# One attention kernel on one core: three by-key PSUM banks in turn, the sums a group earlier, and divided lists in the closing stage

## The chip, the core and the metric

One core of a Trainium2 chip runs the whole kernel. The metric is the device time of one execution in microseconds; the median of three runs is compared. The engines are TensorE (PE in the profile, with its weight loads as PEld), VectorE (DVE), ScalarE (ACT), GpSimd (POOL) and SyncE (SP), which here only starts DMAs. They run side by side, each through its own instructions in order, and wait for each other on semaphores.

## What is computed

A token-mixing layer (linear attention with a 1024x1024 mask), then softmax attention with a relative position bias, then a feed-forward layer with 8 experts of which each row uses 2. The batch is 4, the rows 1024, the width 64. The part in which the change lies:

```python
attn = einsum('bnhd,bmhd->bhnm', q * scale, k)           # 4 batches x 8 heads = 32 heads
attn = softmax(attn + rpb_table[rel_idx], axis=-1)       # 1024 x 1024 per head
out = einsum('bhnm,bmhd->bnhd', attn, v)                 # dh = 8
h = h + out @ proj_w + proj_b
xn = layernorm(h) * gamma + beta
top_vals, top_idx = top_k(xn @ Wr + br, 2)
w_full = one_hot(top_idx) weighted by softmax(top_vals)
for e in range(8):
    y += (gelu(xn @ W1[e] + b1[e]) @ W2[e] + b2[e]) * w_full[..., e]
h = h + y
```

## The kernel before

**Heads.** The 32 heads (`G`) are worked on in 8 groups of 4 (`RING`); `g` is the head, `u` its place in the group, `it` the group. A head has 8 steps (`s`, `NT`), each for 128 rows. Every score is computed twice, once in each layout. *By query* (`scores_by_query`, L1393; two matmuls of 128x512 into banks 0 to 3) it is needed for the row maxima: VectorE reduces 128x1024 scores to 128x1 per step (L929; L932 and L933 for step 0), two heads ahead of the head whose probabilities are computed. GpSimd splits the eight maxima of a head into three bf16 parts (L643 to L646), VectorE transposes them (L943) and SyncE sends them as rows into the operands of the by-key matmuls (`maxima` to `q_ring`, 16 DMAs, `send_max_rows`). *By key* (`scores_by_key`, L1472, two matmuls of 128x512, j = 0 and 1; in step 7 three more of 128x128 for the corner, L1476) the score comes out with the maximum already subtracted, transposed as the product with the values needs it. ScalarE takes the exponential of each half (L803) into `probs`, and TensorE multiplies with the values (`values`, L1487, four matmuls of 32x256), two steps behind, into bank 7. Once per head ScalarE copies bank 7 out (L792, after the first half of step 2), and the first values matmul of the head waits for that.

The matmuls of the two layouts each use one half of the rows of the array (j = 0 the lower, j = 1 the upper), so two neighbours on different halves can run together.

Per step TensorE's order is: the by-key half (s, 1), then the half (s+1, 0), then values of step s-2, then the two by-query halves (in step 2 these first). Ahead of (s, 1) it waits for both exponentials of the step before. The banks of the by-key halves are

```python
def key_bank(s, j):
    return S2A + (2 if j else s % 2)       # S2A = 4
```

so every half j = 1 goes to bank 6, and the halves j = 0 alternate between 4 and 5.

**Sums.** The values matmul also gives the row sums of the probabilities. They go out with the output, are read again (`load_sums`), inverted by VectorE (`invert_sums`, L1059, 128x64 per batch), stored (`store_inverse`), read in the layout of the output (`load_inverse`) and multiplied by GpSimd (`scale_attention`, L660). For batches 0 to 2 the loads go out at the start of the last group (u = 0), the reciprocals stand at its head u = 0, step 5, and the inverse sums are loaded at u = 1.

**Last group.** Beside its heads TensorE does `project_attention` (L1503) for batches 0 to 2, `turn_norm` (L1527) and `logits` (L1538) of batch 0, `turn_logits` (L1550) of batch 0; VectorE's chain of residual (L1067, L1069), mean and variance (L899 to L909), normalized rows (L917) and the choice of the experts follows for batch 0. GpSimd gives the power (L603) in between.

**Closing stage.** 32 units `k` (batch `k // 8`, expert `k % 8`): TensorE `up` (L1636), `spread` of the weights (L1649) and `down` (L1662, bias L1659); ScalarE gelu (L822); VectorE the multiply by the weights (L1225). Between units stand the pieces of the next batches (norm, logits, choice, weights) as tables `WITHIN` on each engine, by unit number. `route_parts` splits the weights into three bf16 parts (four operations of 128x64, on VectorE), and TensorE's `turn_weights` turns them.

The order of all this is written out by hand on each engine; TensorE and ScalarE go through groups 1 to 6 in a loop of one group.

## Time and profile before

| | |
|---|---|
| time, median of 3 runs (lowest to highest) | 543.24 us (541.85 to 543.96) |
| the profiled execution | 541.1 us, its span 539.3 us |
| mean granted TensorE clock in it | 0.973 |
| TensorE busy | 507.7 us, 94% of the span |
| VectorE busy | 449.2 us, 83% |
| ScalarE busy | 360.6 us, 67% |
| GpSimd busy | 100.8 us, 19% |

The span is from the first to the last instruction of the profiled execution. In it the token-mixing layer and the projections run until about 140 us, the heads until about 440 us (beside them, from about 407 us, the preparation of the closing stage), and the closing 32 units to the end. Busy shares are of each engine's own instructions. The granted clock is a share of TensorE's full clock.

### The profile page before, as it was taken

To read this page: it belongs to the slowest core of one execution; us is meant where nothing else is said; L and a number is where in the kernel's file an instruction comes from. 1 tells how busy PE (TensorE), PEld (TensorE's weight loads), DVE (VectorE), ACT (ScalarE), POOL (GpSimd) and SP (SyncE) were. 2 spreads that over 40 slices of the span, in tenths; PEclk is the share of its full clock that TensorE was granted. 3 is DMA by queue.
4 is the path that set the end of the run, shared out by engine and by line. 5 is a ranking of instruction groups with operands and counts; after the bars stand their busy time and mean duration, and the time that the engine had idled before them with its cause. 6 is when DMAs were issued, how large, how long until landed. Compare 5 with 4: busy or idle time off the path is not lost. (4 is left out here: it accounts for less than half of the span.)

```text
span 539.3 us, 13018 instructions
## 1 busy us (share of the span) xinstructions
PE 507.7 (94%) x4152; PEld 170.0 (32%) x4156; DVE 449.2 (83%) x625; ACT 360.6 (67%) x643; POOL 100.8 (19%) x229
## 2 busy tenths in 40 slices
PE   7999898678999999999999999999999799999996
PEld 6233333221333333333333333333332332242221
DVE  3548687967999999999999999999999676787753
ACT  2011222456899999999999999999998666536452
POOL 9731013134010010101101011010111511211100
PEclk9999999965999999999999999999999989999999
DMA  7930269483233232332323323232342101000000
GB/s 269 243 82 2 59 203 257 131 242 117 58 93 82 70 90 74 89 82 72 88 68 92 79 78 85 66 94 77 82 133 73 39 12 46 10 19 2 19 21 19
DMA packets 53185, 47.39 MB, mean 88 GB/s; under 512 B 26298, under 2 KB 41123, under 8 KB 53155
## 3 DMA queue, kind: packets, MB, share of 16 engines
q1 hardware_dynamic: 53154, 47.00, 31.9%
q8 instruction: 18, 0.29, 0.2%
q14 instruction: 13, 0.10, 0.1%
HBM read 30.80 MB, written 16.70 MB: 88 GB/s over the span
## 5 line engine op out<-in xcount | busy, mean ns | idle before, releaser
L803 ACT ACTIVATE probs<-ps 128x512 f32<-128x512 f32 x512 | 278.7, 598 | 35.0 <-PE ps L1472 22.9
L929 DVE TENSOR_REDUCE nmax<-ps 128x1 f32<-128x1024 f32 x210 | 242.6, 1214 | 4.6 <-PE ps L1393 4.3
L1487 PE MATMUL ps<-probs,v_ring 128*32 128x256 f32 x2048 | 164.9, 395 | 0.3 <-ACT o_t L792 0.3
L1472 PE MATMUL ps<-q_ring,k_ring 51*128 51x512 bf16 x512 | 102.2, 386 | 2.9 <-ACT probs L803 2.0
L1393 PE MATMUL ps<-k_ring,q_ring 48*128 48x512 bf16 x480 | 95.1, 390 | 0.3
L1487 PEld LDWEIGHTS ps<-probs,v_ring 128*32 128x32 f32 x2048 | 40.6, 108 | 61.9 <-issue 34.5
L1225 DVE TENSOR_TENSOR probs<-probs,ps 128x1024 f32<-128x1024 f32 x32 | 39.0, 1220 | 20.0 <-PE ps L1649 13.7
L822 ACT ACTIVATE probs<-ps,wide_w 128x1024 f32<-128x1024 f32 x32 | 35.0, 1112 | 27.9 <-PE ps L1636 26.4
L1393 PEld LDWEIGHTS ps<-k_ring,q_ring 48*128 48x128 bf16 x480 | 23.2, 93 | 95.2 <-issue 65.2
L954 DVE SCALAR_TENSOR_TENSOR gated<-ps,v_s,gamma_sb 128x1024 f32<-128x1024 f32 x32 | 40.7, 1281 | 14.1 <-PE ps L1315 13.6
L643 POOL TENSOR_TENSOR max_p<-nmax,zeros 128x8 bf16<-128x8 f32 x32 | 6.4, 200 | 245.5 <-DVE nmax L929 232.0
L1472 PEld LDWEIGHTS ps<-q_ring,k_ring 51*128 51x128 bf16 x512 | 30.6, 94 | 48.0 <-issue 23.4
L1326 PE MATMUL ps<-gated,v_s 128*64 128x512 f32 x128 | 34.5, 617 | 7.0 <-DVE gated L954 6.2
L1636 PE MATMUL ps<-gamma_sb,up_w 64*128 64x512 f32 x128 | 36.7, 640 | 0.5 <-DVE gamma_sb L1188 0.5
L1315 PE MATMUL ps<-x_rows,k_t 64*128 64x512 f32 x128 | 35.9, 639 | 0.0
L932 DVE TENSOR_REDUCE nmax<-ps 128x1 f32<-128x896 f32 x32 | 34.9, 1090 | 0.4 <-PE ps L1445 0.3
L1662 PE MATMUL ps<-probs,wide_w 128*64 128x512 f32 x128 | 34.5, 618 | 0.4 <-DVE probs L1225 0.4
L603 POOL TENSOR_TENSOR rstd<-vare,half_pow 128x8 f32<-128x8 f32 x8 | 13.2, 1647 | 77.6 <-DVE vare L909 77.6
L703 ACT ACTIVATE k_t<-ps,w_fold 128x1024 f32<-128x1024 f32 x4 | 4.5, 1113 | 31.4 <-PE ps L1286 31.4
L1315 PEld LDWEIGHTS ps<-x_rows,k_t 64*128 64x128 f32 x128 | 9.7, 184 | 24.9 <-issue 21.6
L1636 PEld LDWEIGHTS ps<-gamma_sb,up_w 64*128 64x128 f32 x128 | 10.1, 185 | 16.9 <-ACT probs L822 13.9
L1326 PEld LDWEIGHTS ps<-gated,v_s 128*64 128x64 f32 x128 | 6.5, 135 | 24.9 <-DVE gated L954 12.7
(177 smaller groups left out, 406.3 us busy)
## 6 DMA issues: line engine op xcount, KB each, us to landing
k_ring<-qk_parts SPq DMA_DIRECT2D x64, 96.0 KB, 2.4
q_ring<-qk_parts SPq DMA_DIRECT2D x64, 96.0 KB, 2.4
gamma_sb<-gamma_t SPq DMA_DIRECT2D x4, 1024.0 KB, 10.3
v_padded<-v_pad SPq DMA_DIRECT2D x4, 1024.0 KB, 5.6
v_ring<-v_padded SPq DMA_DIRECT2D x32, 128.0 KB, 3.2
outputs<-o_t SPq DMA_DIRECT2D x32, 128.0 KB
qk_parts<-qk_h SPq DMA_DIRECT2D x8, 384.0 KB, 4.7
x_ring<-bias_parts SPq DMA_DIRECT2D x32, 96.0 KB, 3.0
```

The lines of the kernel that those rows point to most:

```text
L803: A.activation(probs[:, s % 4, HALF * j:HALF * (j + 1)], ps[:, key_bank(s, j), :], ACT.Exp).then_inc(exp_done[j], 1)
L822: A.activation(hid[:, k % 2, :], ps[:, bank:bank + 2, :].rearrange("p a n -> p (a n)"), ACT.Gelu, bias=b1_s[:, e:e + 1]).then_inc(gelu_don ...
L929: V.tensor_reduce(nmax[:, par, s:s + 1], scores, AX, ALU.max, negate=True).then_inc(s1_reduced[s % 2], 1)
L932: V.tensor_reduce(nmax[:, par, 0:1], scores[:, 0:T - P], AX, ALU.max, negate=True)
L954: V.scalar_tensor_tensor(out=gated[:, s % 2, :], in0=ps[:, 2 * (s % 2):2 * (s % 2) + 2, :].rearrange("p a n -> p (a n)"), scalar=v_s[:, b ...
L1225: V.tensor_tensor(hid_w[:, k % 2, :], hid[:, k % 2, :], ps[:, 4:6, :].rearrange("p a n -> p (a n)"), ALU.mult).then_inc(hid_scaled, 1)
L1315: last = mm(ps[:, 2 * (s % 2) + j, :], k_t[rows, b % 2, P * s:P * (s + 1)], x_half(b, j), start=True, stop=True)
L1326: last = mm(ps[D * j:D * (j + 1), 4, :], v_s[:, b % 2, s, 0:D], gated[:, s % 2, HALF * j:HALF * (j + 1)], start=(s == 0), stop=(s == NT - 1))
L1393: return mm(ps[:, bank + j, :], q_ring[rows, u, P * s:P * (s + 1)], k_ring[rows, u, HALF * j:HALF * (j + 1)], start=True, stop=True)
L1472: last = mm(ps[:, key_bank(s, j), :], k_ring[rows, u, P * s:P * (s + 1)], q_ring[rows, u, HALF * j:HALF * (j + 1)], start=True, stop=not c ...
L1487: last = mm(ps[VC * j:VC * (j + 1), PVB, 0:2 * P], v_ring[:, u, m, :], probs[:, m % 4, 2 * P * j:2 * P * (j + 1)], start=(m == 0), stop=(m ...
L1636: last = mm(ps[:, bank + j, :], up_w[rows, HID * e:HID * (e + 1)], xf[rows, b, :], start=True, stop=True)
```

## The change

- `key_bank` takes the half's number over all heads (16 per head) modulo 3, so the by-key halves of both kinds go through banks 4, 5, 6 in turn.
- TensorE waits ahead of each by-key half for one exponential, not for two ahead of the pair, and the two by-query halves of a step stand between the by-key halves (s, 1) and (s+1, 0); lower half first. The values matmuls follow the pair in each step.
- Because the bank of a head depends on its number modulo 3, the loops of TensorE and ScalarE hold three groups (twelve heads) and are gone through twice.
- `load_sums`, the reciprocals and `store_inverse` move into the second last group (SyncE at u = 2 and 3, VectorE at u = 3, step 3); the inverse sums of batches 0 and 1 are loaded at u = 0 of the last group, batch 2's at u = 1. The loops of SyncE and VectorE are a group or two shorter for it.
- In the closing stage VectorE's pieces are cut into smaller ones and divided over more units; `w_top2` falls away (the weights are multiplied by the inverse sum at the end, one operation fewer). `route_parts` of batches 1 to 3 is done by GpSimd; the affine copy of the normalized rows of batch 1 goes from ScalarE to VectorE, and `logits(1)` goes ahead of unit 0. The tables of TensorE and ScalarE and some of their waits are rewritten to match.

The core of the diff:

```diff
-        def key_bank(s, j):
-            return S2A + (2 if j else s % 2)
+        def key_bank(head, s, j):
+            return S2A + (NT * 2 * head + 2 * s + j) % 3
...
-                    if last and u == 0:
+                    if inverting and u == 2:
                         for i in range(2):
                             sp.wait_ge(o_stored[i], 16 * (G - NH) // 2 + 1)
                         for b in range(B - 1):
                             load_sums(b)
-                    if last and u == 1:
...
+                    if inverting and u == RING - 1:
                         for b in range(B - 1):
                             store_inverse(b)
+                    if last and u == 0:
+                        for b in range(B - 2):
+                            load_inverse(b)
                     if last and u == 1:
-                        for b in range(1, B - 1):
-                            load_inverse(b)
+                        load_inverse(B - 2)
...
-            with sp.Fori(1, G // RING - 1) as it:
+            with sp.Fori(1, G // RING - 2) as it:
                 attend_sp(it, False, False)
+            attend_sp(G // RING - 2, False, False, True)
...
+                step(1, gp.tensor_tensor(p0, full, zero, ALU.add))
+                step(2, gp.tensor_tensor(rest, full, p0, ALU.subtract))
+                step(3, gp.tensor_tensor(p1, rest, zero, ALU.add))
+                gp.tensor_tensor(p2, rest, p1, ALU.subtract).then_inc(w_split, 1)
...
+            route_parts(1)
...
+            route_parts(2)
...
+            exp_gap(3)
+            route_parts(3)
...
-            with act.Fori(1, G // RING - 1) as it:
-                attend_act(it, False, False)
-            attend_act(G // RING - 1, False, True)
+            attend_act(0, 0, True, False)
+            with act.Fori(1, G // RING - 1, 3) as it:
+                for n in range(3):
+                    attend_act(it + n, 1 + n, False, False)
+            attend_act(G // RING - 1, G // RING - 1, False, True)
...
+                        if inverting and (u, s) == (RING - 1, 3):
                             for b in range(B - 1):
                                 invert_sums(b)
...
-            with dve.Fori(1, G // RING - 1, 2) as it:
+            with dve.Fori(1, G // RING - 3, 2) as it:
                 attend_dve(it, 1, False, False)
                 attend_dve(it + 1, 0, False, False)
+            attend_dve(G // RING - 3, 1, False, False)
+            attend_dve(G // RING - 2, 0, False, False, True)
             attend_dve(G // RING - 1, 1, False, True)
...
-                step(V.tensor_tensor(tiles_e(hot1, h), tiles_e(hot1, h), over_e(w_top1, h), ALU.mult))
-                step(V.tensor_tensor(tiles_e(hot2, h), tiles_e(hot2, h), over_e(w_top2, h), ALU.mult))
+                step(V.tensor_tensor(tiles_e(hot2, h), tiles_e(hot2, h), over_e(e_gap, h), ALU.mult))
                 step(V.tensor_tensor(tiles_e(w_full, h), tiles_e(hot1, h), tiles_e(hot2, h), ALU.add))
+                last = V.tensor_tensor(tiles_e(w_full, h), tiles_e(w_full, h), over_e(w_top1, h), ALU.mult)
+                if h:
+                    last.then_inc(w_full_ready, 1)
+                else:
+                    step(last)
...
-                               (weights_copy, 0)):
+                               (center, 2), (logits_bias, 0), (first_top, 0), (rank_top, 0), (first_pick, 0), (scale, 1),
+                               (without_first, 0), (second_value, 0), (second_top, 0), (rank_top, 0), (second_pick, 0),
+                               (norm_affine, 1), (inverse_sum, 0), (all_weights, 0), (route_parts, 0),
+                               (weights_copy, 0), (variance, 2)):
...
+            def whole_residual(b):
+                residual(b, 0)
+            WITHIN = {0: [(scale, 2), (logits_bias, 1)],
+                      1: [(first_top, 1), (invert_sums, 3)],
+                      2: [(rank_top, 1), (first_pick, 1), (without_first, 1)],
...
+                      6: [(first_top, 2), (rank_top, 2)],
+                      7: [(first_pick, 2), (without_first, 2)],
+                      8: [(second_value, 2), (second_top, 2), (rank_top, 2)],
+                      9: [(add_residual, 3)],
+                      10: [(center_mean, 3)],
+                      11: [(center_rest, 3)],
+                      12: [(whole_residual, 0)],
+                      13: [(second_pick, 2), (inverse_sum, 2), (all_weights, 2)],
+                      14: [(variance, 3)],
+                      15: [(scale, 3)],
+                      18: [(logits_bias, 3), (first_top, 3), (rank_top, 3)],
+                      19: [(first_pick, 3), (without_first, 3), (second_value, 3)],
+                      20: [(second_top, 3), (rank_top, 3), (second_pick, 3)],
+                      21: [(inverse_sum, 3), (all_weights, 3)],
+                      25: [(whole_residual, 1)],
+                      27: [(whole_residual, 2)]}
...
-                if k > E and k % E == 2:
-                    residual(k // E - 1, 0)
...
+                if h == 1:
+                    pe.wait_ge(lg_read, 3)
...
-                        if s == NT - 1 and not end:
-                            pe.wait_ge(max_rows[v % 2][0], it * (2 * N_MAX_ROWS) + ((u + 1) // 2 + 1) * N_MAX_ROWS)
                         if s == 0:
...
-                        for j in range(2):
-                            pe.wait_ge(exp_done[j], g * NT + (s + 1))
-                        scores_by_key(s, u, 1)
-                        if s + 1 < NT:
-                            scores_by_key(s + 1, u, 0)
-                        elif not end:
-                            scores_by_key(0, v, 0)
+                        pe.wait_ge(exp_done[0], g * NT + (s + 1))
+                        scores_by_key(head, s, u, 1)
...
+                        def next_by_key():
+                            pe.wait_ge(exp_done[1], g * NT + (s + 1))
+                            if s + 1 < NT:
...
+                                scores_by_key(head + 1, 0, v, 0)
+                        if ahead:
+                            scores_lower(g + 2, s, (u + 2) % RING)
+                            scores_upper(g + 2, s, (u + 2) % RING)
+                        next_by_key()
...
+                        if s >= 2:
                             values(it, g, s - 2, u)
-                        if ahead:
-                            scores_upper(g + 2, s, (u + 2) % RING)
...
-                        if s == 2:
-                            values(it, g, 0, u)
...
-            with pe.Fori(1, G // RING - 1) as it:
-                attend_pe(it, False, False)
-            attend_pe(G // RING - 1, False, True)
...
+            attend_pe(0, 0, True, False)
+            with pe.Fori(1, G // RING - 1, 3) as it:
+                for n in range(3):
+                    attend_pe(it + n, 1 + n, False, False)
+            attend_pe(G // RING - 1, G // RING - 1, False, True)
...
-            WITHIN = {0: (logits, 1), 2: (turn_logits, 1), 4: (turn_norm, 2), 5: (logits, 2), E - 1: (turn_weights, 1),
-                      E: (project_attention, 3), E + 1: (finish, 0), E + 3: (turn_logits, 2), E + 4: (turn_norm, 3),
-                      E + 5: (logits, 3), 2 * E - 1: (turn_weights, 2), 2 * E: (turn_logits, 3), 2 * E + 1: (finish, 1),
-                      2 * E + 4: (turn_weights, 3), 3 * E + 1: (finish, 2)}
...
+            WITHIN = {0: (turn_logits, 1), 1: (turn_norm, 2), 2: (logits, 2), 3: (turn_logits, 2), E - 1: (turn_weights, 1),
+                      E: (project_attention, 3), E + 2: (finish, 0), 2 * E - 1: (turn_weights, 2), 2 * E: (turn_norm, 3),
+                      2 * E + 1: (logits, 3), 2 * E + 2: (turn_logits, 3), 3 * E - 1: (turn_weights, 3),
+                      3 * E: (finish, 1), 3 * E + 2: (finish, 2)}
...
             up(0)
+            logits(1)
             turn_weights(0)
```

**TensorE, ordinary steps of a head in the first group.** The rows are matmuls in program order: `q_ring,k_ring` are by-key halves, `k_ring,q_ring` by-query halves, `probs,v_ring` the values. Before:

```order
L1487 MATMUL ps<-probs,v_ring 32x256 [waits exp_done1,exp_done0]
L1487 MATMUL ps<-probs,v_ring 32x256 x3
L1393 MATMUL ps<-k_ring,q_ring 128x512 [waits s1_reduced0]
L1393 MATMUL ps<-k_ring,q_ring 128x512
L1472 MATMUL ps<-q_ring,k_ring 128x512 [waits exp_done1,exp_done0]
L1472 MATMUL ps<-q_ring,k_ring 128x512
```

After (by-key now L1537, by-query L1458, values L1552):

```order
L1552 MATMUL ps<-probs,v_ring 32x256 [waits exp_done1,exp_done0]
L1552 MATMUL ps<-probs,v_ring 32x256 x3
L1537 MATMUL ps<-q_ring,k_ring 128x512 [waits exp_done0]
L1458 MATMUL ps<-k_ring,q_ring 128x512 [waits s1_reduced0]
L1458 MATMUL ps<-k_ring,q_ring 128x512
L1537 MATMUL ps<-q_ring,k_ring 128x512 [waits exp_done1]
```

The by-query halves moved from behind the values to between the by-key halves, and the wait for `exp_done1` from ahead of the first by-key half to ahead of the second.

**VectorE, where the sums are inverted.** L929 and L932 are the row maxima (after: L959, L962), L943 is the transpose (L973). Before, at the head of the last group:

```order
L932 TENSOR_REDUCE nmax<-ps 128x1 [waits s1_ready,max_split]
L933 ISA k_t,corner_max<-ps,k_t 128x128
L933 ISA corner_max 128x1
L943 STREAM_TRANSPOSE max_t<-max_p 128x32 [waits max_rows1_1,max_rows1_0,max_split]
L929 TENSOR_REDUCE nmax<-ps 128x1 [waits s1_ready] x5
L1059 RECIPROCAL inverse<-sums 128x64 [waits sums_loaded0] x3
```

After, in the last head of the second last group:

```order
L962 TENSOR_REDUCE nmax<-ps 128x1 [waits s1_ready,max_split]
L963 ISA k_t,corner_max<-ps,k_t 128x128
L963 ISA corner_max 128x1
L973 STREAM_TRANSPOSE max_t<-max_p 128x32 [waits max_rows0_1,max_rows0_0,max_split]
L959 TENSOR_REDUCE nmax<-ps 128x1 [waits s1_ready] x3
L1089 RECIPROCAL inverse<-sums 128x64 [waits sums_loaded0] x3
L959 TENSOR_REDUCE nmax<-ps 128x1 [waits s1_ready] x4
```

The three reciprocals moved one head ahead and stand behind step 3 of the maxima.

**VectorE in the closing stage, around unit 8.** L1225 (after: L1292) is the multiply of a unit; what stands between two of them is that unit's list. Before:

```order
L1225 TENSOR_TENSOR probs<-probs,ps 128x1024 [waits down_done,spread_done,gelu_done] x2
L1069 TENSOR_TENSOR h_all<-h_all,ps 128x512 [waits h_biased,proj_done]
L899 TENSOR_REDUCE mean<-h_all 128x8 [waits res_seq]
L900 TENSOR_SCALAR nmean<-mean 128x8 [waits norm_seq]
L901 TENSOR_TENSOR xc<-h_all,nmean 128x512 [waits norm_seq]
L1225 TENSOR_TENSOR probs<-probs,ps 128x1024 [waits down_done,spread_done,gelu_done]
```

After:

```order
L1292 TENSOR_TENSOR probs<-probs,ps 128x1024 [waits spread_done,down_done,gelu_done,route_seq]
L1099 TENSOR_TENSOR h_all<-h_all,ps 128x512 [waits h_biased,proj_done]
L1292 TENSOR_TENSOR probs<-probs,ps 128x1024 [waits down_done,spread_done,gelu_done]
L921 TENSOR_REDUCE mean<-h_all 128x8 [waits res_seq]
L922 TENSOR_SCALAR nmean<-mean 128x8 [waits norm_seq]
L1292 TENSOR_TENSOR probs<-probs,ps 128x1024 [waits spread_done,down_done,gelu_done,norm_seq]
L927 TENSOR_TENSOR xc<-h_all,nmean 128x512
```

The four operations that stood behind one multiply stand behind three.

## Rows read from the trace of the kernel before

**Rows 1.** Stretches: length, busy (count) of PE, PEld, DVE, ACT, POOL; clock, DMA share, GB/s

```profile
200.00:240.00 40.00, 39.98 (x414) 12.71 (x410) 39.31 (x46) 36.89 (x71) 4.33 (x20) 1.00 0.31 80
...
432.00:435.00 3.00, 3.00 (x16) 1.08 (x18) 1.99 (x4) 1.08 (x2) 0.28 (x1) 0.50 0.02 5
```

**Rows 2.** Timeline of TensorE, 300 to 322 us: start, length, engine, line, operation

```profile
302.07 0.39 PE L1472 MATMUL ps<-q_ring,k_ring 51*128 51x512 bf16 x2
...
303.22 0.39 PE L1472 MATMUL ps<-q_ring,k_ring 51*128 51x512 bf16 x2
...
305.06 0.64 PE L1487 MATMUL ps<-probs,v_ring 128*32 128x256 f32 x8
...
309.43 0.34 PE L1476 MATMUL ps<-flip_b,x_ring 128*128 128x128 bf16 x3
309.70 0.64 PE L1487 MATMUL ps<-probs,v_ring 128*32 128x256 f32 x8
310.27 0.39 PE L1393 MATMUL ps<-k_ring,q_ring 48*128 48x512 bf16 x2
...
310.81 0.64 PE L1487 MATMUL ps<-probs,v_ring 128*32 128x256 f32 x8
```

**Rows 3.** Timeline of ScalarE in the same head, three short windows

```profile
302.48 1.09 ACT L803 ACTIVATE probs<-ps 128x512 f32<-128x512 f32 x2
...
303.63 0.60 ACT L803 ACTIVATE probs<-ps 128x512 f32<-128x512 f32 x1
...
304.60 0.39 ACT L792 ACTIVATE o_t<-ps 128x256 f32<-128x256 f32 x1
```

**Rows 4.** Timeline of VectorE over the heads, and its waits, 160 to 420 us

```profile
140.16 1.09 DVE L932 TENSOR_REDUCE nmax<-ps 128x1 f32<-128x896 f32 x1
...
169.06 1.09 DVE L932 TENSOR_REDUCE nmax<-ps 128x1 f32<-128x896 f32 x1
...
265.05 1.09 DVE L932 TENSOR_REDUCE nmax<-ps 128x1 f32<-128x896 f32 x1
...
266.35 0.21 DVE L943 STREAM_TRANSPOSE max_t<-max_p 128x32 bf16<-128x32 bf16 x1
266.48 5.71 DVE L929 TENSOR_REDUCE nmax<-ps 128x1 f32<-128x1024 f32 x5
...
389.66 1.09 DVE L932 TENSOR_REDUCE nmax<-ps 128x1 f32<-128x896 f32 x1
...
410.06 1.09 DVE L932 TENSOR_REDUCE nmax<-ps 128x1 f32<-128x896 f32 x1
...
DVE max_t L943 <- POOL max_p L646: 2.8, 17, 0.2
```

**Rows 5.** Timeline of VectorE and TensorE where the sums are inverted

```profile
406.34 1.37 DVE L1059 RECIPROCAL inverse<-sums 128x64 f32<-128x64 f32 x3
...
407.50 0.39 PE L1472 MATMUL ps<-q_ring,k_ring 51*128 51x512 bf16 x2 [0.92 <-DMA q_ring<-maxima]
```

**Rows 6.** Timeline of TensorE and VectorE in the last group

```profile
420.36 1.11 PE L1503 MATMUL ps<-wide_w,ao_all 64*128 64x64 f32 x16
...
424.04 0.21 DVE L943 STREAM_TRANSPOSE max_t<-max_p 128x32 bf16<-128x32 bf16 x1 [4.32 <-POOL max_p L646]
424.18 0.65 DVE L1067 TENSOR_TENSOR h_all<-h_all,ps 128x512 f32<-128x512 f32 x1
...
431.88 1.12 PE L1527 MATMUL ps<-ident,hn 128*128 128x128 f32 x4 [3.36 <-DVE hn L917]
```

**Rows 7.** Waits, 446 to 540 us: total, times, longest

```profile
PE ps L1649 <- DVE probs L1225: 0.6, 2, 0.4
```

**Rows 8.** Timeline of GpSimd, two operations of different size

```profile
421.31 1.27 POOL L660 TENSOR_TENSOR ao_all<-ao_all,x_rows 128x512 f32<-128x512 f32 x1 [0.42 <-DMA x_rows<-inverse_sums]
...
422.97 0.20 POOL L643 TENSOR_TENSOR max_p<-nmax,zeros 128x8 bf16<-128x8 f32 x1
```

**Rows 9.** DMA queues, 130 to 210 us: packets, MB, share of 16 engines

```profile
q8 instruction: 7, 0.11, 0.6%
```

More of the change, by code:

```diff
@@ L792, in output_copy, with attend_act @@
                 A.activation(o_t[:, v % 2, :], ps[:, PVB, 0:2 * P], ACT.Copy).then_inc(o_copied[v], 1)
-            def attend_act(it, first, last):
+            def attend_act(it, group, first, last):
                 for u in range(RING):
@@ L1085, in norm_affine, with attend_dve @@
                 V.tensor_scalar(xf[:, b, :], ps[:, 1, :], gam_c, bet_c, ALU.mult, ALU.add).then_inc(xf_ready, 1)
-            def attend_dve(it, odd, first, last):
+            def attend_dve(it, odd, first, last, inverting=False):
                 for u in range(RING):
@@ L1475, in scores_by_key @@
                     for i in range(PARTS):
-                        last = mm(ps[:, key_bank(s, j), 0:P], x_ring[:, u, i, :], flip_b[:, :], start=False,
+                        last = mm(ps[:, key_bank(head, s, j), 0:P], x_ring[:, u, i, :], flip_b[:, :], start=False,
                                   stop=(i == PARTS - 1))
@@ L1571, in _, with attend_pe @@
                       (3, 1): [(turn_logits, 0)], (3, 4): [(turn_norm, 1)]}
-            def attend_pe(it, first, last):
+            def attend_pe(it, group, first, last):
                 for u in range(RING):
-                    g = it * RING + u
+                    g, head = it * RING + u, group * RING + u
                     ahead = not (last and u >= RING - 2)
```

126 lines of the change are left out of this document (69 added, 57 removed).

## The prediction

> **What bounds the kernel now.** I read the table of stretches first. Between 200 and 240 us TensorE is busy all of 40 us, VectorE 39.3 and ScalarE 36.9 [rows 1]: three engines near their ends, so the shares don't say which one paces a head. The starts do. In a head's ordinary step the two by-key matmuls (L1472) begin at 302.07 and 303.22, 1.15 us apart [rows 2]. ScalarE's exponential of the second half of step s starts 0.41 us after them (302.48, 303.63) and takes 0.60 [rows 3]; it ends at 303.08, and the next by-key matmuls start 0.14 later. 0.41 + 0.60 + 0.14 is the 1.15. That is a loop through one PSUM bank: every second half is written to bank 6, which has to be read before the next one may come. TensorE alone needs less: in the step behind the corner matmuls, whose banks had long been read, the values matmuls start at 309.70 and 310.81, 1.11 apart [rows 2].
>
> VectorE is the next limit. A head's row 0 starts at 265.05 and its transpose at 266.35, 1.30 later; five row maxima take 5.71, of which the last is 1.21, so one comes each 1.13 [rows 4]. A head asks 1.30 + 0.13 + 7 x 1.13 = 9.34 us of it. In 17 of the 24 heads from 170 to 391 us the transpose waits for GpSimd's parts of the maxima, 2.8 us in all, 0.16 each [rows 4], which is 0.11 per head on average: 9.45. Measured are 9.59 (169.06 to 389.66, 23 heads) and 9.63 in the three before [rows 4].
>
> After the heads a chain bounds the kernel: GpSimd scales three batches of attention output when the inverse sums land and only then splits the last maxima; VectorE waits 4.32 us for that, starts the residual at 424.18, and TensorE stands 3.36 us until the first normalized rows come [rows 6]. The closing 32 units are packed on TensorE but for 0.6 us in two waits [rows 7].
>
> **The change part by part.**
>
> *Three banks in turn.* Half n of the by-key scores takes bank n mod 3, and each half waits for the exponential three halves back, not for both of the step before. The loop of 1.15 per step is gone: the second half's matmul now needs an exponential that started about one step earlier. What is late next? TensorE: 8 x 1.11 + 0.27 for the corner (309.43 to 309.70 [rows 2]) + one wait for the output copy. That copy's way is: exponential 0.41 after the matmul of step 1, the next one 0.49 later (302.48 + 1.09 - 0.60 [rows 3] is the second one's start), the copy about 0.48 later, 0.39 long [rows 3], 0.07 to TensorE (304.99 to 305.06 [rows 2]): 1.84. TensorE by itself would be there after 1.11 + 0.54 (310.27 to 310.81 [rows 2]) = 1.65, so it waits 0.19: 9.34 per head. VectorE: 9.45. So VectorE paces the head: 9.59 to 9.45 in 23 heads is **-3.1 us**, and 9.63 to 9.45 in three **-0.5 us**. Bounds: 9.34, if no transpose waits (-5.6 and -0.9); 9.59, if another wait keeps the period (0).
>
> *A step's by-query halves now stand between its two by-key matmuls.* Four matmuls on alternating row halves as before, equally many waits; those for ScalarE move from before a pair to before each single one. I take 0, since a wait that is over costs nothing where it stood before. If it does cost, see the third rival.
>
> *Loops of twelve heads instead of four* on TensorE and ScalarE, gone through twice. Taken as 0 here: the return of the loop costs nothing visible in before.
>
> *Sums in the second last group.* The nine loads go out 19 us earlier but in the same place of a head, so that head's maxima again come late: in before TensorE stood until 407.50, 0.92 us, for the landing of that head's maxima, and VectorE's three reciprocals (406.34, 1.37 long, 1.28 of it added) lay in that stand [rows 5]. Now the reciprocals come a head later, at step 3, where VectorE has no slack. Before, the two heads with both took 410.06 - 389.66 = 20.40 [rows 4]; now 2 x 9.45 + 1.28 + 0.9 = 21.1: **+0.7 us**. Bounds -0.2 (the loads no longer late) to +1.3.
>
> *The last group.* Inverse sums are there one head earlier, so GpSimd has scaled all three batches before the last row maximum, and the transpose can follow it after some 1.4 us, at about 421.1. Then the projection on TensorE is last: it starts at 420.36 and runs 1.11 [rows 6]; the residual starts at 421.5 in place of 424.18: **-2.7 us** for the chain. TensorE stands about 1 us then in place of 3.36. In before the granted clock was 0.50 from 432 to 435 us, at the end of that stand, with TensorE busy all 3.0 us [rows 1]: that is the lower level, 1.2 GHz, and the work is some 1.4 us longer than at 2.4. I take it that the shorter stand leaves the clock at 2.4 GHz: **-1.4 us**. Bounds: 0 and -1.4 for the clock; up to -0.6 more where single waits of TensorE for exponentials (0.2 each) go too. The second batch's affine copy moves from ScalarE into VectorE's routing chain (0.7 us, with 2 us of TensorE's work behind it as cover) and its logits ahead of the first unit: moved, not added.
>
> *Closing lists.* VectorE's pieces are cut so that each unit carries about 1 us beside its multiply; the multiply with its pieces no longer overruns the unit. That ends the two waits: **-0.6 us** [rows 7], bounds 0 and -1.4. Parts on GpSimd: four operations of 128x64 per batch. Nearest rows: 0.20 us for 128x8 and 1.27 for 128x512 [rows 8]; linear between them 0.33, with 0.08 between two, 1.6 us a batch. TensorE turns the weights two units (4.6 us) after VectorE's last piece, so this is hidden up to about 1 us per operation, below the upper row even.
>
> **Sum.** -3.1 - 0.5 + 0.7 - 2.7 - 1.4 - 0.6 = -7.6. The profiled execution took 541.1 us (span 539.3), so 533.5 for one like it. The median of the three runs was 543.24; the forecast for the median is **535.6 us**.
>
> **A rule weighed.** In before 7 packets of 16 KB of instructions were fetched between 130 and 210 us, 0.6% of 16 engines over 80 us, so 1.1 us each [rows 9]; none shows later while the loop returns. The Trainium skill (Runtime: NRT & Kernel Launch, section Instruction fetch mechanics) says that TensorE holds 128 KiB of instructions, 2048 of them, and that a branch to code that isn't held stalls until it is fetched. By that rule a loop of four heads fits and one of twelve (an estimate from the page: some 2900) doesn't.
>
> **The rivals.**
> 1. *The return of the long loop waits for its code.* It would do so once on TensorE, 1.1 us for one packet [rows 9] and perhaps as much again for ScalarE's: +1.1 to +2.2, so 536.7 to 537.8. For it: three times the code, and all packets fell in the first passage. Against: that first passage ran at the same period as later ones.
> 2. *The heads keep their period and the clock drops again.* VectorE then waits for rows that the copy's wait (1.84) or a late parts chain delays, and TensorE's first stand, though short, still ends in the lower clock. Then 0 - 0 + 0.7 - 2.7 + 0 - 0 = -2.0: 541.2. For it: VectorE, GpSimd's chain and the copy lie within 0.15 us of each other. Against: each alone is below 9.45.
> 3. *Slower: single waits break the pairs.* Two matmuls on different row halves start together now (0.39 us for two of 0.39). If the wait inside a pair makes the second late each time, a step grows. TensorE has (9.45 - 9.34) / 8 = 0.014 us per step to spare, and the forecast gain is used up at 7.6 / (27 x 8) + 0.014 = 0.05. At 0.1 per step it is 27 x (0.8 - 0.11) = +18.6, so 554. Against: a wait that is over shows no cost between two matmuls of before (row pairs with and without one keep the same distances).
>
> **How the numbers follow.** Forecast 0.46, rival 1 0.22, rival 2 0.18, rival 3 0.10, a larger gain (no transpose waits, 531 to 533) 0.04. The forecast's own range runs from 530.5 (9.34 per head, all bounds good) to 540.5. The range of 8 in 10, 531 to 543.5, adds rivals 1 and 2 and leaves out rival 3 and the far ends. A measurement tells some 0.5%, 2.7 us, from no change. Faster by more: forecast, rival 1, the larger gain and a fifth of rival 2, 0.75; within: the rest of rival 2, 0.14; slower: 0.11.
>
> **What would show each step.** Heads of 9.45 with VectorE idle only before transposes; TensorE idle a little before by-query matmuls, with VectorE as releaser (rival 2: idle on the copy; rival 3: by-key and by-query matmuls of a pair starting apart, heads over 9.6). A longer head near the middle, at the loop's return (rival 1). One head with 1 us of waiting for maxima rows and the next with the reciprocals, near 380 us, none near 407. The residual at the end of the projection, a stand of about 1 us, clock 1.00 there. No wait of TensorE for the multiply in the closing units, GpSimd's parts near 0.3 us each. The forecast is wrong if the one-bank loop isn't what sets 1.15: then the period stays though no exponential is waited for.

## The result, and the profile after the change

| | median (lowest to highest) | runs | ratio to before, 95% interval |
|---|---|---|---|
| before | 543.41 us (540.96 to 545.14) | 18 | |
| changed | 539.55 us (536.38 to 543.15) | 18 | 0.9931 (0.9911 to 0.9950) |

The change makes the kernel 0.7% faster: 3.8 us, where 7.6 were forecast. The time lies in the stated range; the size of the gain is half. The profiled execution took 537.7 us, its span is 535.9 (before: 541.1 and 539.3).

**Heads.** Timeline of VectorE in the changed kernel (L962 is the row maximum that opens a head, as L932 in [rows 4]):

```profile
139.45 1.09 DVE L962 TENSOR_REDUCE nmax<-ps 128x1 f32<-128x896 f32 x1
...
167.43 1.08 DVE L962 TENSOR_REDUCE nmax<-ps 128x1 f32<-128x896 f32 x1
...
262.17 1.08 DVE L962 TENSOR_REDUCE nmax<-ps 128x1 f32<-128x896 f32 x1
271.50 1.08 DVE L962 TENSOR_REDUCE nmax<-ps 128x1 f32<-128x896 f32 x1
284.96 1.09 DVE L962 TENSOR_REDUCE nmax<-ps 128x1 f32<-128x896 f32 x1 [3.87 <-PE ps L1458]
295.95 1.08 DVE L962 TENSOR_REDUCE nmax<-ps 128x1 f32<-128x896 f32 x1
...
380.34 1.09 DVE L962 TENSOR_REDUCE nmax<-ps 128x1 f32<-128x896 f32 x1
```

Three heads from 139.45 take 9.33 each, eleven from 167.43 take 9.46, nine from 295.95 take 9.38; before 9.63 and 9.59. Between them stand two heads of 13.46 and 10.99 us: 24.45, where two of before take 19.17. That is 5.3 us against before, and about 5.5 against two heads of 9.46. The head in front of all these is shorter too, 11.60 in place of 12.49, which is to be seen in VectorE's timeline of the changed kernel and of the kernel before:

```profile
127.85 1.08 DVE L962 TENSOR_REDUCE nmax<-ps 128x1 f32<-128x896 f32 x1
```

```profile
127.67 1.09 DVE L932 TENSOR_REDUCE nmax<-ps 128x1 f32<-128x896 f32 x1
```

Back to the two long heads. At this place TensorE and ScalarE return to the head of their loops. Timeline of TensorE there, then of ScalarE:

```profile
279.67 0.64 PE L1552 MATMUL ps<-probs,v_ring 128*32 128x256 f32 x8
283.89 0.60 PE L1537 MATMUL ps<-q_ring,k_ring 51*128 51x512 bf16 x1 [3.59 <-ACT probs L826]
...
285.99 0.60 PE L1537 MATMUL ps<-q_ring,k_ring 51*128 51x512 bf16 x1
...
287.97 0.60 PE L1537 MATMUL ps<-q_ring,k_ring 51*128 51x512 bf16 x1
...
289.46 0.39 PE L1537 MATMUL ps<-q_ring,k_ring 51*128 51x512 bf16 x1
```

```profile
283.00 0.60 ACT L826 ACTIVATE probs<-ps 128x512 f32<-128x512 f32 x1 [2.85 <-issue]
```

And the stretches there (columns as in [rows 1]), with the instruction queue from 250 to 300 us:

```profile
280.00:284.00 4.00, 0.41 (x9) 0.10 (x1) 1.09 (x1) 0.75 (x2) 0.80 (x4) 0.75 0.32 82
284.00:289.00 5.00, 5.00 (x32) 0.91 (x35) 2.65 (x6) 3.00 (x6) 0.28 (x1) 0.52 0.19 44
```

```profile
q8 instruction: 6, 0.10, 0.9%
q14 instruction: 3, 0.02, 0.2%
```

TensorE stands 3.59 us, behind an exponential that ScalarE has all data for and issues 2.85 us late. Then TensorE runs at the lower of its two clocks, 1.2 GHz (0.52 granted on average from 284 to 289 us): the three steps from 283.89 to 289.46 take 5.57 us in place of 3.3, 2.2 more. Stand and clock together are 5.8 us, of which 5.5 show in the length of the two heads. Blocks of instructions are still fetched at this time, and to the end of the heads; in the kernel before none came from 220 to 400 us.

**Sums and the last group.** VectorE and TensorE, with the stretch behind the first transposes:

```profile
401.46 1.08 DVE L962 TENSOR_REDUCE nmax<-ps 128x1 f32<-128x896 f32 x1
...
410.78 1.08 DVE L962 TENSOR_REDUCE nmax<-ps 128x1 f32<-128x896 f32 x1
...
421.75 0.21 DVE L973 STREAM_TRANSPOSE max_t<-max_p 128x32 bf16<-128x32 bf16 x1 [1.53 <-POOL max_p L649]
422.49 0.69 DVE L1097 TENSOR_TENSOR h_all<-h_all,ps 128x512 f32<-128x512 f32 x1 [0.53 <-PE ps L1568]
```

```profile
389.42 0.37 PE L1537 MATMUL ps<-q_ring,k_ring 51*128 51x512 bf16 x1 [0.96 <-DMA q_ring<-maxima]
...
421.33 1.11 PE L1568 MATMUL ps<-wide_w,ao_all 64*128 64x64 f32 x16
...
430.23 0.66 PE L1592 MATMUL ps<-ident,hn 128*128 128x128 f32 x4 [0.93 <-DVE hn L947]
```

```profile
430.00:440.00 10.00, 9.48 (x88) 3.38 (x88) 8.75 (x24) 7.24 (x16) 2.67 (x2) 1.00 0.05 16
```

The two heads with late maxima and reciprocals take 401.46 - 380.34 = 21.12. From the last row maximum's head to the first residual it is 422.49 - 410.78 = 11.71 us, before 424.18 - 410.06 = 14.12 [rows 4, 6]: 2.4 less. The residual now waits for the projection. TensorE's stand is 0.93 in place of 3.36, and the clock stays at 1.00.

**Closing.** Waits from 444 to 536 us, and GpSimd's parts:

```profile
PE ps L1717 <- DVE probs L1292: 0.5, 2, 0.4
PE ps L1730 <- DVE probs L1292: 0.4, 1, 0.4
```

```profile
462.72 0.29 POOL L688 TENSOR_TENSOR w_p<-w_full,zeros 128x64 bf16<-128x64 f32 x1 [3.24 <-DVE w_full L1219]
463.10 0.31 POOL L689 TENSOR_TENSOR w_rest<-w_full,w_p 128x64 f32<-128x64 f32 x1
```

The two waits of `spread` (L1717) for the multiply are still there. The one of `down` (L1730) was there before as well (0.4 us, at L1662). From residual to end it is 535.9 - 422.49 = 113.4 us, before 115.1: 1.7 less.

### The profile page after: what moved, and what is told of

It is laid out like the page before. It is cut to its first block, busy times and chain, and to the rows that moved or that the text cites. A ratio compares the mean times of both kernels' runs of the same rounds, so it can differ in the third digit from the quotient of the medians.

```text
span 535.9 us, 12636 instructions
## 1 busy us (share of the span) xinstructions
PE 501.2 (94%) x4152; PEld 150.8 (28%) x4156; DVE 443.4 (83%) x610; ACT 361.4 (67%) x642; POOL 104.3 (19%) x241
## 4 chain that ended last, share of the span: by engine, by line
PE 68%; ACT 10%; DVE 9%; issue 8%; DMA 1%; POOL 1%; ACTq 1%; SPq 0%; DVEq 0%; POOLq 0%
PE ps L1552 19%; PE ps L1537 12%; ACT probs L826 7%; PE ps L1458 6%; PE ps L1704 6%; PE ps L1730 6%; PE ps L1391 4%; PE ps L1380 4%; DVE gated L984 2%; ACT o_t L815 2%; PE ps L1541 2%; PE ps L1717 1%; DVE qk_rest L1024 1%; DVE nmax L959 1%; PE ps L1605 1%
## 5 line engine op out<-in xcount | busy, mean ns | idle before, releaser
L959 DVE TENSOR_REDUCE nmax<-ps 128x1 f32<-128x1024 f32 x210 | 240.1, 1212 | 3.3 <-PE ps L1458 3.1
L1552 PE MATMUL ps<-probs,v_ring 128*32 128x256 f32 x2048 | 165.4, 396 | 3.6 <-ACT o_t L815 0.2
L1537 PE MATMUL ps<-q_ring,k_ring 51*128 51x512 bf16 x512 | 159.5, 390 | 4.5 <-ACT probs L826 3.6
L1458 PE MATMUL ps<-k_ring,q_ring 48*128 48x512 bf16 x480 | 144.8, 390 | 0.7 <-DVE nmax L959 0.7
L1552 PEld LDWEIGHTS ps<-probs,v_ring 128*32 128x32 f32 x2048 | 40.6, 108 | 103.3 <-ACT probs L826 73.7
L1537 PEld LDWEIGHTS ps<-q_ring,k_ring 51*128 51x128 bf16 x512 | 32.0, 95 | 112.1 <-issue 100.5
L1292 DVE TENSOR_TENSOR probs<-probs,ps 128x1024 f32<-128x1024 f32 x32 | 39.1, 1220 | 24.9 <-PE ps L1717 22.9
L962 DVE TENSOR_REDUCE nmax<-ps 128x1 f32<-128x896 f32 x32 | 34.7, 1084 | 5.5 <-PE ps L1458 3.9
L1730 PE MATMUL ps<-probs,wide_w 128*64 128x512 f32 x128 | 34.5, 618 | 0.4 <-DVE probs L1292 0.4
L1458 PEld LDWEIGHTS ps<-k_ring,q_ring 48*128 48x128 bf16 x480 | 25.3, 94 | 1.9 <-DVE nmax L959 1.0
L815 ACT ACTIVATE o_t<-ps 128x256 f32<-128x256 f32 x32 | 12.6, 393 | 1.3 <-PE ps L1552 1.3
```

Of the source, the lines that this page charges most:

```text
L959: V.tensor_reduce(nmax[:, par, s:s + 1], scores, AX, ALU.max, negate=True).then_inc(s1_reduced[s % 2], 1)
L1292: V.tensor_tensor(hid_w[:, k % 2, :], hid[:, k % 2, :], ps[:, 4:6, :].rearrange("p a n -> p (a n)"), ALU.mult).then_inc(hid_scaled, 1)
L1458: return mm(ps[:, bank + j, :], q_ring[rows, u, P * s:P * (s + 1)], k_ring[rows, u, HALF * j:HALF * (j + 1)], start=True, stop=True)
L1537: last = mm(ps[:, key_bank(head, s, j), :], k_ring[rows, u, P * s:P * (s + 1)], q_ring[rows, u, HALF * j:HALF * (j + 1)], start=True, stop ...
L1552: last = mm(ps[VC * j:VC * (j + 1), PVB, 0:2 * P], v_ring[:, u, m, :], probs[:, m % 4, 2 * P * j:2 * P * (j + 1)], start=(m == 0), stop=(m ...
L1730: last = mm(ps[D * j:D * (j + 1), 6, :], w2_s[:, e, :], hid_w[:, k % 2, HALF * j:HALF * (j + 1)], start=False, stop=(e == E - 1))
```

## The experiments

r1 to r4, r5 to r8 and r9 to r11 ran on one chip each, beside the kernel before, whose median there was 543.5 to 543.9 us. Where kernels of different groups are compared, the difference by the ratios stands beside that of the medians.

### Is it the loop's return?

**r1: no loop** on TensorE and ScalarE.

```diff
-            with pe.Fori(1, G // RING - 1, 3) as it:
-                for n in range(3):
-                    attend_pe(it + n, 1 + n, False, False)
+            for group in range(1, G // RING - 1):
+                attend_pe(group, group, False, False)
```

(the same for ScalarE)

> The changed kernel, but TensorE and ScalarE go through groups 1 to 6 without a loop. Theory A (the loop's return waits for code: in the changed kernel the two heads at it take 13.46 + 10.99 us where others take 9.33 to 9.53): both are 9.3 to 9.5, no stand near 280 us, clock 1.00 there, and the whole is 5.5 us shorter: 534 us, a ratio of 0.983 to before. Rival B (code has to be fetched anyway, and the stand comes from the amount of it, wherever it is): stands appear at other places, 538 to 542 us.

534.42 us, ratio 0.9841 (0.9817 to 0.9866). The two heads at the place of the return take 9.50 and 9.52, and the clock there is 1.00. VectorE's timeline, and the stretch:

```profile
272.65 1.08 DVE L961 TENSOR_REDUCE nmax<-ps 128x1 f32<-128x896 f32 x1
...
282.15 1.08 DVE L961 TENSOR_REDUCE nmax<-ps 128x1 f32<-128x896 f32 x1
...
291.67 1.08 DVE L961 TENSOR_REDUCE nmax<-ps 128x1 f32<-128x896 f32 x1
```

```profile
270.00:290.00 20.00, 19.75 (x213) 5.35 (x213) 19.60 (x24) 18.76 (x36) 2.17 (x10) 1.00 0.31 78
```

Theory A holds. The return costs 539.55 - 534.42 = 5.1 us between the medians, 4.9 by the ratios. One head, from 253.02 us, takes 10.26 in this version, with TensorE standing 0.51 us for an exponential; why is open.

**r2: ScalarE alone without the loop; r3: TensorE alone.** The same edit on one engine.

> The changed kernel, but only ScalarE without the loop; TensorE keeps its loop of twelve heads. If ScalarE's code alone was late (its row says 2.85 us of issue ahead of an exponential at 283.00, and TensorE stands on that exponential): as without both loops, 534 us. If TensorE's code is late too, behind ScalarE's: a stand of 1 to 4 us remains near 280 us, with TensorE's own issue in the waits, 535.5 to 539 us.

539.15 us, ratio 0.9916 (0.9894 to 0.9937). TensorE's timeline at the return:

```profile
287.61 0.60 PE L1536 MATMUL ps<-q_ring,k_ring 51*128 51x512 bf16 x1 [4.19 <-issue]
```

> The changed kernel, but only TensorE without the loop; ScalarE keeps it. If ScalarE's code alone was late: nothing changes, 539.5 us and a stand of 3.6 us near 280 us. If TensorE's code was the late one: 534 us and no stand.

537.14 us, ratio 0.9883 (0.9845 to 0.9921). ScalarE's timeline at the return, then TensorE's:

```profile
282.83 2.55 ACT L826 ACTIVATE probs<-ps 128x512 f32<-128x512 f32 x5 [2.35 <-issue]
```

```profile
283.48 0.39 PE L1537 MATMUL ps<-q_ring,k_ring 51*128 51x512 bf16 x1 [1.74 <-ACT probs L826]
```

For r2 the second case came true, just above the range it gave; for r3 neither did, it lies between, and its six times spread from 533.89 to 541.78. Each engine is late by itself: TensorE's return makes it stand 4.2 us, ScalarE's makes ScalarE stand 2.35 us and TensorE, behind it, 1.7. In the changed kernel the two latenesses run side by side, so of the 5.1 us ScalarE's loop gives back 0.4 when it alone is taken out, and TensorE's 2.4. With TensorE's loop alone two heads take 25.3 us, with ScalarE's alone one takes 12.95. That TensorE was late in the changed kernel too, where the row names ScalarE as the releaser, is concluded from r2; no row of the changed kernel shows it.

**r10: loops of eight heads** in three passes (on the version r4, below, whose banks allow any length).

```diff
-            with pe.Fori(1, G // RING - 1) as it:
-                attend_pe(it, 0, False, False)
+            with pe.Fori(1, G // RING - 1, 2) as it:
+                for n in range(2):
+                    attend_pe(it + n, 0, False, False)
```

> The version with short loops, but two groups (eight heads) to a pass, three passes. Theory A (a loop that is longer than what an engine holds of instructions waits at its return, one that is shorter doesn't; in the changed kernel's twelve heads the trace has 2660 instructions of TensorE and 501 of ScalarE, registers not counted, so eight heads are some 1770 and 334; four heads, 890 and 167, return without a stand). By the Trainium skill (Runtime: NRT & Kernel Launch, Instruction fetch mechanics: 2048 instructions for TensorE, 512 for the others, in blocks of 256) eight heads are held on both, twelve on TensorE not, and on ScalarE about not: no stand, 535.3 us, heads of 9.50. Rival B: any return to code older than the last blocks stalls: two stands of 4 to 6 us in all parts, 545 us.

547.63 us, ratio 1.0056 (1.0031 to 1.0082), 12.4 us more than r4 with four heads (11.0 by the ratios). TensorE's timeline at the first return, and the stretch behind it:

```profile
248.34 0.58 PE L1537 MATMUL ps<-q_ring,k_ring 51*128 51x512 bf16 x1 [3.12 <-issue]
```

```profile
248.00:254.00 6.00, 5.66 (x36) 1.09 (x36) 3.17 (x6) 3.58 (x7) 0.28 (x1) 0.50 0.18 44
```

TensorE's waits from 200 to 430 us have both returns in one row:

```profile
PE ps L1537 <- issue: 6.4, 2, 3.3
```

Two stands of 3.1 and 3.3 us, each with a lower clock behind it (0.50 from 248 to 254 us, 0.72 on average from 331 to 337); the pairs of heads there take 25.75 and 24.17 us in place of 19.0. The expected case of no stand failed, and rival B happened, at some 12 us. Both stands are TensorE's own issue: about 1770 recorded instructions (two thirds of the 2660 of twelve heads, weight loads and register and semaphore operations among them) return late, about 890 don't. The Trainium skill (Runtime: NRT & Kernel Launch, section Instruction fetch mechanics) says that a branch to code outside what is held stalls until it is fetched; the stands agree. Its 2048 instructions for TensorE, taken as the longest loop that returns without a stand, were my estimate from the page, and the measurement decides against that use of them. Where between four and eight heads the bound lies was not tried.

### Banks or order?

**r4: loops of four heads**, with banks that repeat every head.

```diff
-            return S2A + (NT * 2 * head + 2 * s + j) % 3
+            return S2A + (1 if (s, j) == (NT - 1, 1) else (2 * s + j) % 3)
...
                         pe.wait_ge(exp_done[0], g * NT + (s + 1))
+                        if s in (0, NT - 1):
+                            pe.wait_ge(exp_done[1], g * NT + (s + 1))
```

> The changed kernel with loops of one group of four heads on TensorE and ScalarE, as before the change. Banks are (2s + j) mod 3 within a head, except that the last half (step 7, j = 1) takes bank 5, so two halves of 16 reuse a bank at distance two, and TensorE waits for the newer exponential there. Theory A: no stand at the return; each of the two places costs at most 0.04 us (1.15 for 1.11, one of them hidden behind the corner), 26 heads: +1 us at most on the unrolled version, 534.5 to 535.5 us, heads of 9.34 to 9.54. Rival: distance two anywhere gives back the period of before, 9.59 a head: 537 to 538 us.

535.27 us, ratio 0.9854 (0.9834 to 0.9874), no stand at a return. The loop is gone through six times here, and no block of instructions comes on q8 from 220 to 400 us. So it is not the branch that costs, but the length of what it goes back over. VectorE's timeline:

```profile
169.53 1.09 DVE L961 TENSOR_REDUCE nmax<-ps 128x1 f32<-128x896 f32 x1
...
378.70 1.09 DVE L961 TENSOR_REDUCE nmax<-ps 128x1 f32<-128x896 f32 x1
```

The 22 heads between take 9.51 each, 0.05 more than without loops (r1: 9.46, with its one long head): the two places at distance two cost about what theory A said.

**r5: the banks of before in the new order**, loops of four heads.

```diff
-            return S2A + (NT * 2 * head + 2 * s + j) % 3
+            return S2A + (2 if j else s % 2)
...
-                        pe.wait_ge(exp_done[0], g * NT + (s + 1))
+                        for j in range(2):
+                            pe.wait_ge(exp_done[j], g * NT + (s + 1))
```

> The changed kernel with the banks of before (every half j = 1 in bank 6), both exponentials waited for ahead of (s, 1), and loops of four heads; the by-query halves stay between the by-key halves. Theory A (the way from a by-key matmul through the exponential of its bank to the next by-key matmul of that bank, 0.41 + 0.60 + 0.14 = 1.15 us, sets the step of before): heads of 9.59 us again, though the order is the new one; without the loop's return of 5.3 us that is 534.4 + 26 x 0.17 = 538.8 us. Rival B (the place of the by-query halves made the gain): heads stay at 9.34 to 9.5, 535 us.

544.38 us, ratio 1.0013 (0.9990 to 1.0036). Timeline of VectorE:

```profile
180.43 1.09 DVE L961 TENSOR_REDUCE nmax<-ps 128x1 f32<-128x896 f32 x1
190.25 1.09 DVE L961 TENSOR_REDUCE nmax<-ps 128x1 f32<-128x896 f32 x1
```

Heads of 9.82, longer than the 9.59 of before: without the banks the new order costs 0.23 a head, so theory A's 9.59 and 538.8 us were missed. TensorE's timeline shows where:

```profile
239.96 0.39 PE L1536 MATMUL ps<-q_ring,k_ring 51*128 51x512 bf16 x1
239.97 0.60 PE L1457 MATMUL ps<-k_ring,q_ring 48*128 48x512 bf16 x2
...
241.13 0.37 PE L1536 MATMUL ps<-q_ring,k_ring 51*128 51x512 bf16 x1
241.24 0.48 PE L1457 MATMUL ps<-k_ring,q_ring 48*128 48x512 bf16 x2
...
242.38 0.38 PE L1536 MATMUL ps<-q_ring,k_ring 51*128 51x512 bf16 x1
```

Steps alternate. Where the by-query half starts together with the by-key half (239.96) the next step comes 1.17 us later, near the 1.15 of the loop through one bank. Where it starts 0.11 us behind (241.13), the next comes after 1.25. That late start inside a pair is the sign that the third rival named; what causes it here is not shown. The direction is theory A's: against r4, which differs in banks and waits only, the old banks cost 0.31 a head and 9.1 us between the medians (8.6 by the ratios).

**r6: the new banks in the order of before** (by-key halves next to each other, by-query halves behind the values).

```diff
-                        if ahead:
-                            scores_lower(g + 2, s, (u + 2) % RING)
-                            scores_upper(g + 2, s, (u + 2) % RING)
                         next_by_key()
...
+                        if ahead:
+                            pe.wait_ge(s1_reduced[s % 2], (g + 2) * (NT // 2) + s // 2)
+                            scores_by_query(g + 2, s, (u + 2) % RING, 1)
+                            scores_by_query(g + 2, s, (u + 2) % RING, 0).then_inc(s1_ready, 1)
```

> The version with short loops (three banks but for the last half of a head) with the by-query halves behind the values matmuls, as before the change, and the by-key halves next to each other, each behind its own exponential. Theory A: the banks make the gain, heads of 9.4 to 9.5, 535.3 us. Rival B (the place of the by-query halves): 9.59, 538 to 539 us. A third outcome: the wait between the two by-key halves, now neighbours, comes each time too late, since the exponential of (s-1, 1) ends as late as before: then 9.59 or more too, with TensorE standing on an exponential in each step.

537.87 us, ratio 0.9890 (0.9852 to 0.9928). VectorE's timeline:

```profile
170.89 1.09 DVE L961 TENSOR_REDUCE nmax<-ps 128x1 f32<-128x896 f32 x1
...
380.23 1.09 DVE L961 TENSOR_REDUCE nmax<-ps 128x1 f32<-128x896 f32 x1
```

The 22 heads between take 9.515 each, as in r4. With three banks the order is worth nothing in these heads; there it is the banks. Around them the order does count in the traces: r6 is 1.3 us longer than r4 ahead of the 22 heads (the head that starts near 130 us takes 12.47 in place of 11.64, the next three 9.49 each in place of 9.37) and 1.0 us longer behind them (the head at 380 us takes 10.70 in place of 9.84). That is near the 2.6 us between the medians (2.0 by the ratios, whose intervals overlap). Why the order counts there is not shown.

### The other two parts, each alone on the kernel before

**r7: the sums alone** (the changes of SyncE, and of VectorE's reciprocals).

```diff
-                    if last and u == 0:
+                    if inverting and u == 2:
...
-                        if last and (u, s) == (0, 5):
+                        if inverting and (u, s) == (RING - 1, 3):
```

> The kernel before with only the sums, reciprocals and inverse sums moved into the second last group. By the terms of the forecast: +0.7 for the two heads with late maxima and the reciprocals, -2.7 for the chain of the last group, -1.4 for the clock: 3.4 us under the kernel before, 540.0 us, ratio 0.9937; stand of TensorE ahead of the first transposes about 1 us and clock 1.00 behind it. Rival: another stand of TensorE of over 3 us remains (the longer routing chain), clock 0.50 behind it, gain under 1.5 us, ratio over 0.997.

540.15 us, ratio 0.9936 (0.9910 to 0.9962). TensorE's timeline and the stretch:

```profile
431.26 0.66 PE L1530 MATMUL ps<-ident,hn 128*128 128x128 f32 x4 [0.74 <-DVE hn L918]
```

```profile
430.00:435.00 5.00, 4.00 (x36) 1.13 (x33) 4.38 (x7) 2.55 (x6) 2.02 (x2) 1.00 0.02 3
```

The theory holds to the size, 0.9937 expected.

**r8: the closing stage alone** (divided lists, parts on GpSimd).

```diff
-                      6: [(route_parts, 1)], E: [(add_residual, 3), (center, 3)], E + 1: [(variance, 3)],
...
+                      9: [(add_residual, 3)],
+                      10: [(center_mean, 3)],
+                      11: [(center_rest, 3)],
```

> The kernel before with only the closing stage's changes (divided lists, parts on GpSimd, logits(1) ahead of unit 0, affine copy of batch 1 on VectorE). By the forecast -0.6 us: 542.8 us, ratio 0.999, no wait of TensorE's spread for the multiply. Rival: the longer VectorE chain ahead of unit 0 costs the copy's 0.7 us and more, ratio 1.000 to 1.003. Second rival: the stages now issued at other places take 1 to 2 us of standing off the units, ratio 0.996 to 0.998.

542.29 us, ratio 0.9984 (0.9965 to 1.0004): not told from no change, and the 0.6 us of the forecast fits as well as nothing. The waits it should have ended are there in this run too (0.5 us in two waits together):

```profile
PE ps L1710 <- DVE probs L1288: 0.5, 2, 0.4
```

### What the heads still wait for, and a faster version

**r9: no loops, the transpose of the maxima a step later.**

```diff
-                        if s == 0 and not (last and u == RING - 1):
+                        if s == 1 and not (last and u == RING - 1):
                             turn_maxima(
```

> The version without loops, with VectorE's transpose of the maxima one step later (behind the maxima of step 1, not of step 0). Theory A: of the heads, those of 9.50 us are the ones whose transpose waits 0.16 us for GpSimd's parts, with no slack on VectorE, and those of 9.33 the ones where it doesn't; one step later it never waits, and all heads take 9.33 to 9.34, TensorE's own length with the wait for the output copy: 13 heads of 9.50 or so lose 0.17 each, 2.2 us, to 532.2 us, ratio 0.980. Rival B: TensorE needs 9.45 on average anyway, the alternation is its own: no change, 534.4. Rival C: the maxima rows go out 1.1 us later and TensorE stands on them once a head: slower, over 540.

537.80 us, ratio 0.9858 (0.9829 to 0.9887): no faster than r1, though the heads do as theory A says (281.79 to 291.13 is 9.34, and nearly all others too; two, from 253.43 and 300.47, take 9.65 and 9.99, and why is open). Nearly all of the loss is in one place, two heads that take 25.9 us in place of 20.5 in r1. TensorE's timeline and the stretch show it:

```profile
386.33 0.58 PE L1536 MATMUL ps<-q_ring,k_ring 51*128 51x512 bf16 x1 [2.32 <-DMA q_ring<-maxima]
```

```profile
386.00:392.00 6.00, 5.67 (x35) 1.10 (x37) 2.39 (x4) 2.82 (x6) 0.67 (x3) 0.50 0.23 61
```

The head with the loads of the sums had 0.96 us of standing on maxima rows in the changed kernel (0.29 in r1 and r2, 1.62 in r3); with the transpose 1.1 us later it has 2.32, and the clock falls behind it, to 0.50 up to 392 us and 0.64 on average from 392 to 398. Rival C's mechanism holds for one head of 32; its 540 us did not come.

**r11: as r9, with the loads of the sums behind the maxima rows** on SyncE's queue.

```diff
-                    if inverting and u == 2:
-                        for i in range(2):
-                            sp.wait_ge(o_stored[i], 16 * (G - NH) // 2 + 1)
-                        for b in range(B - 1):
-                            load_sums(b)
...
                         send_max_rows(it * 2 + (u + 1) // 2, (u + 1) % 2, (u + 1) % RING, outputs_and_values)
+                    if inverting and u == 2:
+                        for i in range(2):
+                            sp.wait_ge(o_stored[i], 16 * (G - NH) // 2 + 1)
+                        for b in range(B - 1):
+                            load_sums(b)
```

> As the version with the late transpose, and the nine loads of the sums stand behind that head's maxima rows on SyncE's queue, not ahead of them. Theory: the stand of TensorE of 0.96 us on maxima rows (at 389.42 in the changed kernel) goes: 1 us less than without, 531.2 us. Rival: the sums land later than VectorE's place for the reciprocals, and VectorE stands there: no gain or a loss of 1 us.

531.90 us, ratio 0.9771 (0.9745 to 0.9797). All waits of TensorE for maxima rows from 200 to 430 us:

```profile
PE ps L1536 <- DMA q_ring<-maxima: 0.6, 2, 0.3
```

The 2.32 us are gone, and the longest wait of TensorE left in the heads is one of 0.7 us. The rival, VectorE standing for sums that land late, did not show: the reciprocals start with no idle time before them. This version computes the same as the changed kernel and beats both: 2.3% under before.

## Why the prediction came out at twice the gain

1. **Loops of twelve heads, "taken as 0 here".** This is the step that failed. Measured: 5.1 us between the medians with and without loops (4.9 by the ratios), 5.5 in the trace, from 3.59 us of standing and 2.2 of lower clock. Rival 1 named the mechanism and had 0.22, but its price, +1.1 to +2.2, was wrong too. I took the time in which a block's packet occupies the engines of the queue, 1.1 us [rows 9], for the time an engine waits when its code isn't there; each engine alone, the runs show 4.2 us of standing for TensorE (r2) and 2.35 for ScalarE (r3). And the lower clock behind a stand, which I had counted in the last group, I left out here. My argument against (all of the first passage at full pace) says nothing on a return: r1 fetches code to the end of the heads too and runs at full pace but for one head.
2. **Three banks: right in mechanism, a little small in size.** -3.1 and -0.5 were forecast for the heads, at 9.45. They take 9.46 in the long first passage and 9.38 later, 9.33 in the first three. TensorE's own 9.34 and VectorE's 9.33 plus the wait for parts are both visible: r9 takes the latter away and nearly all heads fall to 9.34. r5 and r6 show that in these heads it is the banks. The head ahead of them, 0.9 us shorter than before, was in no term.
3. **By-query halves between, 0: right in the 22 heads** (r6 against r4), not around them: there the traces give the new place 1.3 us ahead and 1.0 behind, which the 0 left out. Rival 3's heads over 9.6 did not come in the changed kernel, where all by-key halves go through three banks; its late start inside a pair is seen in r5, with the old banks.
4. **Sums, +0.7: right in mechanism.** 21.12 us for the two heads against 21.1, with the late rows (0.96) and the reciprocals where the text put them. That the sizes meet so closely is luck: the same two heads take 20.45 us in r1 and r2, 20.29 in r4 and 21.78 in r3, as the stand on the late rows goes from none that the waits list (r4) to 1.62 us (r3).
5. **Last group, -2.7 and -1.4; closing, -0.6.** Measured -2.4 up to the residual, -1.7 behind it, against -4.7 together. r7 alone gives 3.4 us, as its terms do. The residual waits 0.53 us for the projection, as the text had it, and the stand is 0.93 us with the clock at 1.00. Rival 2, heads as before and a second drop of the clock there, did not come. The closing term's reason was wrong: the waits it was to end are there (0.5 us in two waits, 0.6 in two before [rows 7]). Its size is within what can't be told from nothing.
6. **Sum.** In ratios r1 (all parts, no loops) is 8.6 us under before; r7's 3.5 and r8's 0.9 leave about 4.2 for the heads, where 3.6 were forecast. 8.6 less 4.9 is the 3.7 to 3.8 measured. Without its loops the changed kernel, which is r1, gains 1.0 us more than forecast, not half of it. That the measured time still lies in the range is owed to the width of the range, which takes in rival 1 and rival 2. The forecast's own upper end, 540.5, does not follow from the bounds either: 0 for the heads, +1.3, -2.7 and 0 for the rest give 541.8.

## What to carry to other kernels

When a change makes a loop body longer, price the return of the loop on each engine by itself, as a latency with the clock behind it, not as a transfer; here a body three times as long cost 5 us, more than any of the change's three parts brought. Code without a loop ran at full pace but for one or two heads, which took up to 0.9 us more, and a bank pattern bent at two places to let the body stay short cost 0.05 us a head. Before an operation is moved later, look for the one round in which its result is already late: two changes that are each right (r9's heads, the sums' new place) met there, and only the order of one queue had to give.

## What was not expected of the hardware

- The return of a loop of eight heads stalls TensorE as one of twelve does (3.1 and 3.3 us; 4.2 alone in r2), a loop of four doesn't. ScalarE with twelve heads, some 500 recorded instructions, stands 2.35 us.
- Stands of TensorE of 0.51 (r1), 0.93 and 0.96 us (the changed kernel) left the granted clock at 1.00. Behind stands of 2.32, 3.1 and more it was 0.50 to 0.52 over the next 5 or 6 us (r9, r10's first, r2, the changed kernel), and in r9 the steps were back at full pace only at 396.5 us, 10 us behind the stand. With one of 1.74 (r3) it fell as well, about 2 us later, behind a further short wait.
- When two engines are late at one place, a row can name only one of them: in the changed kernel TensorE's row names ScalarE. TensorE's own lateness, 4.19 us, is seen only in r2, where ScalarE has no loop.
